# Norms of the query halves from TensorE sums, a split one-hot in the tail, and another order on VectorE and GpSimd

### What is the reference?

```python
q = (hidden_states @ Wq.T + bq).reshape(b, s, H, QD)          # H = 8, QD = 64
mu = jnp.mean(q, axis=-1, keepdims=True)
var = jnp.mean((q - mu) ** 2, axis=-1, keepdims=True)
q = (q - mu) / jnp.sqrt(var + 1e-05) * ln_g + ln_b
q0, q1 = (q[..., :HALF], q[..., HALF:])                        # HALF = 32
s0 = jnp.einsum('bshq,eq->bshe', _l2norm(q0), _l2norm(keys0))
s1 = jnp.einsum('bshq,eq->bshe', _l2norm(q1), _l2norm(keys1))
sc0, ix0 = jax.lax.top_k(s0, K)                                # K = 16 of 64
sc1, ix1 = jax.lax.top_k(s1, K)
cs = (sc0[..., :, None] + sc1[..., None, :]).reshape(b, s, H, K * K)
ci = (ix0[..., :, None] + ix1[..., None, :]).reshape(b, s, H, K * K)
fs, pos = jax.lax.top_k(cs, K)
fi = jnp.take_along_axis(ci, pos, axis=-1)
w = jax.nn.softmax(fs, axis=-1)
inner = jnp.einsum('bsd,bshkd->bshk', hidden_states, expert_down[fi])
act = jax.nn.gelu(inner, approximate=False)
out = jnp.einsum('bshk,bshko->bso', act * w, expert_up[fi])
```

### What was edited?

The norms of the halves no longer come from squares of the shifted query. With q = r·g + b (r the centred query times q_rs), the sum over a half of q² is q_rs²·sum(qc²g²) + q_rs·sum(2·qc·g·b) + sum(b²). TensorE gives the first sum from the squares it already sums (half_c gets four more columns with g²) and the second by one more matmul with the prepared weights wgb, plus a row; GpSimd puts them together in four small operations. ScalarE's squares and VectorE's reduction of them go. The prepared weights cost new setup work on VectorE, and two small loads.

In iterations 7 and later VectorE writes 8 of the 16 rows of ohlb, and ScalarE makes the other 8 with Abs and then Relu.

From iteration 2 on GpSimd makes q_rs ahead of keym, and VectorE q_r (and att_sub) ahead of the second maxima. VectorE's second pair maxima, and the attention sums and probabilities of the k=1 slot, move ahead of base; on GpSimd the token deviation of the k=1 slot moves between q_rn and q_n.

```diff
@@ GpSimd @@
+            def half_norms(t0):
+                rs = q_rs[:, :].unsqueeze(2).broadcast_to([P, H, 2])
+                gp.wait_ge(F["rq"], t0 + 1)
+                G.tensor_tensor(q_un[:, :, :].rearrange("p (c j) s -> p c j s", j=2),
+                                head_sums[:, :, 2:6].rearrange("p c (j s) -> p c j s", s=2),
+                                q_rs[:, :].rearrange("p (c j) -> p c j", j=2).unsqueeze(3).broadcast_to([P, 4, 2, 2]),
+                                ALU.mult).then_inc(F["un1"], 1)
+                gp.wait_ge(F["un1"], t0 + 1)
+                G.tensor_tensor(q_un[:, :, :], q_un[:, :, :], q_ss[:, 24:24 + HS].rearrange("p (h s) -> p h s", s=2),
+                                ALU.add).then_inc(F["un2"], 1)
+                gp.wait_ge(F["un2"], t0 + 1)
+                G.tensor_tensor(q_un[:, :, :], q_un[:, :, :], rs, ALU.mult).then_inc(F["un3"], 1)
+                gp.wait_ge(F["un3"], t0 + 1)
+                G.tensor_tensor(q_un[:, :, :], q_un[:, :, :], b_norm[:, :, :], ALU.add).then_inc(F["un4"], 1)
...
             def slot(i, k, on):
...
+                if q_on and steady(i):
+                    deviation(t0)
                 if list_on:
                     gp.wait_ge(S["lt"], tl + 1)
                     gp.wait_ge(S["second"], tl)
                     G.tensor_tensor(keym[:, :, :], key[:, :, :], keylt[:, :, :], ALU.mult).then_inc(S["mask"], 1)
                 if q_on:
-                    deviation(t0)
-                if q_on:
+                    if not steady(i):
+                        deviation(t0)
+                    half_norms(t0)
                     shifted(t0)
...
                 if q_on and k == 1:
-                    unit_halves(t0)
+                    unit_powers(t0)
                 if att and k == 0:
                     slice_weights(b)
                 if att and k == 1:
                     token_deviation(b)
+                if q_on and k == 1:
+                    unit_products(t0)
@@ VectorE @@
-            def half_squares(t0):
-                dv.wait_ge(F["sq2"], t0 + 1)
-                V.tensor_reduce(q_t2[:, :], q_sq2[:, :, :], AX, ALU.add).then_inc(F["t3"], 1)
-                dv.wait_ge(F["t3"], t0 + 1)
-                V.tensor_scalar(q_ss2[:, :], q_t2[:, :], 1e-24, None, ALU.max).then_inc(F["ss2"], 1)
+                dv.wait_ge(F["un4"], t0)
+                V.tensor_tensor(q_ss[:, :], bank[:, 384:384 + 24 + HS], sums_c[:, :], ALU.add).then_inc(F["ss"], 1)
+
+            def half_norms(t0):
+                dv.wait_ge(F["un4"], t0 + 1)
+                V.tensor_scalar(q_ss2[:, :], q_un[:, :, :].rearrange("p h s -> p (h s)"), 1e-24, None,
+                                ALU.max).then_inc(F["un"], 1)
...
                 if sc_on:
-                    V.tensor_tensor(ohlb[:, :, :], lo_t[:, :].unsqueeze(1).broadcast_to([P, LO, P]),
-                                    lo_iota[:, :, :], ALU.is_equal).then_inc(S["ohlb"], 1)
+                    nl = LD if shared_rows(i) else LO
+                    V.tensor_tensor(ohlb[:, 0:nl, :], lo_t[:, :].unsqueeze(1).broadcast_to([P, nl, P]),
+                                    lo_iota[:, 0:nl, :], ALU.is_equal).then_inc(S["ohlb"], 1)
...
+                if pair_on and sc_on and k == 1:
+                    second_pairs(tp, H // 2, H).then_inc(S["wsecond"], 1)
+                if q_on and steady(i):
+                    query_scaled(t0)
+                    if att and k == 0:
+                        att_sub(b)
                 if list_on:
                     dv.wait_ge(row_parts, 1)
                     dv.wait_ge(S["mask"], tl + 1)
                     next_eight(k, 0, HS // 2)
-                if att and k == 0:
+                if att and k == 0 and not steady(i):
                     att_sub(b)
-                if q_on:
+                if q_on and not steady(i):
                     query_scaled(t0)
+                if att and k == 1 and not sums_first:
+                    att_smax(b)
+                if list_on:
+                    next_eight(k, HS // 2, HS * 3 // 4)
                 if att and k == 0:
                     att_sum(b)
                     att_rsum(b)
                 if att and k == 1 and not sums_first:
-                    att_smax(b)
+                    att_ssum(b)
+                    att_probs(b)
                 if list_on:
-                    next_eight(k, HS // 2, HS).then_inc(S["second"], 1)
+                    next_eight(k, HS * 3 // 4, HS).then_inc(S["second"], 1)
                 if q_on and k == 0:
-                    half_squares(t0)
+                    half_norms(t0)
@@ VectorE, setup @@
+            V.tensor_tensor(q_r[:, :, :], wqg[:, :, :], b_two[:, :].unsqueeze(1).broadcast_to([D, H, DH]),
+                            ALU.mult).then_inc(setup_g, 1)
+            dv.wait_ge(setup_g, 5)
+            V.tensor_reduce(rows[:, BGB:ROWS], q_1[0:1, :, :].rearrange("p h (s d) -> p (h s) d", d=HALF), AX,
+                            ALU.add).then_inc(setup_t, 1)
...
+            V.tensor_reduce(wgb[:, :], q_r[:, :, :].rearrange("p h (s d) -> p (h s) d", d=HALF), AX,
+                            ALU.add).then_inc(setup_g, 1)
...
+            split(15, BGB, ROWS)
@@ TensorE @@
-            def query_sums(t0, bank=pM):
+            def query_sums(k, t0, bank=pM):
+                pe.wait_ge(row_parts, 3)
+                pe.wait_ge(F["ss"], t0)
+                T.matmul(bank[:, 408:408 + HS], x2T[k][:, :], wgb[:, :], start=True, stop=False)
+                row_bias(bank[:, 408:408 + HS], BGB, HS)
                 pe.wait_ge(F["sq"], t0 + 1)
-                pe.wait_ge(F["ss"], t0)
                 for c in range(4):
-                    last = T.matmul(bank[:, 384 + 2 * c:386 + 2 * c], q_sq[:, c, :], half_c[:, :], start=True, stop=True)
+                    last = T.matmul(bank[:, 384 + 6 * c:390 + 6 * c], q_sq[:, c, :], half_c[:, :], start=True, stop=True)
@@ ScalarE @@
-            def half_squares(t0):
-                ac.wait_ge(F["q1"], t0 + 1)
-                C.activation(q_sq2[:, :, :].rearrange("p l d -> p (l d)"),
-                             q_1[:, :, :].rearrange("p h d -> p (h d)"), ACT.Square).then_inc(F["sq2"], 1)
...
+            def low_distances(ts):
+                ac.wait_ge(S["t3"], ts + 1)
+                for n in range(LD, LO):
+                    last = C.activation(lo_far[:, n - LD, :], lo_t[:, :], ACT.Abs, bias=lo_minus[:, n:n + 1])
+                last.then_inc(S["far"], 1)
...
                 for n in range(2):
-                    copy(by_half(ohl, n), by_half(ohlb, n)).then_inc(S["ohl"], 1)
+                    if shared_rows(i):
+                        copy(by_half(ohl[:, 0:LD, :], n), by_half(ohlb[:, 0:LD, :], n))
+                        C.activation(by_half(ohl[:, LD:LO, :], n), by_half(lo_far[:, :, :], n), ACT.Relu,
+                                     bias=1.0, scale=-1.0).then_inc(S["ohl"], 1)
+                    else:
+                        copy(by_half(ohl[:, :, :], n), by_half(ohlb[:, :, :], n)).then_inc(S["ohl"], 1)
```

More of the change, by code:

```diff
@@ L31, in tower_program @@
     HI = E // LO
+    LD = 8
     EPS = 1e-5
@@ L52, in tower_program @@
     BQG, BLG, BOUT = 0, INNER, INNER + HM
-    ROWS = BOUT + D
+    BGB = BOUT + D
+    ROWS = BGB + HS
     ctx = ExitStack()
@@ L72, in tower_program @@
         bqcT = sb("bqcT", [P, 4])
-        half_c = sb("half_c", [P, 2])
+        half_c = sb("half_c", [P, 6])
+        g_col = sb("g_col", [P, 1])
+        b_two = sb("b_two", [P, DH])
+        b_sq = sb("b_sq", [P, DH])
+        b_half = sb("b_half", [P, 2])
+        b_norm = sb("b_norm", [P, H, 2])
+        wgb = sb("wgb", [D, HS])
+        sums_c = sb("sums_c", [P, 24 + HS])
         rest = sb("rest", [1, 2, ROWS])
@@ L157, in tower_program @@
         q_sq = sb("q_sq", [P, 4, P])
-        q_ss = sb("q_ss", [P, H])
+        q_ss = sb("q_ss", [P, 24 + HS])
+        q_un = sb("q_un", [P, H, 2])
+        q_ss2 = sb("q_ss2", [P, HS])
         q_rs = sb("q_rs", [P, H])
@@ L192, in tower_program @@
         ohlb = sb("ohlb", [P, LO, P], BF16)
+        lo_minus = sb("lo_minus", [P, LO])
+        lo_far = sb("lo_far", [P, LO - LD, P], BF16)
         ohl = sb("ohl", [P, LO, P])
@@ L209, in tower_program @@
         ids_in = sem("ids_in"); gathered0 = sem("gathered0"); gathered1 = sem("gathered1"); gathered = sem("gathered"); gathered2 = sem("gathered2")
-        logit_weight = sem("logit_weight"); row_parts = sem("row_parts")
+        logit_weight = sem("logit_weight"); row_parts = sem("row_parts"); setup_g = sem("setup_g")
         pc = sem("pc"); setup_v = sem("setup_v"); setup_p = sem("setup_p"); setup_t = sem("setup_t")
@@ L218, in tower_program @@
             "st", "mv", "t", "rs", "x2", "x2Tp", "x2T", "qc", "q", "inner", "ssp", "sq", "gate", "ss", "t2", "rq", "qr", "q1",
-            "sq2", "ss2", "t3", "rn", "qn", "qnTp", "qnT", "sc", "y")}
+            "un1", "un2", "un3", "un4", "un", "rn", "qn", "qnTp", "qnT", "sc", "y")}
```

(87 more changed lines are left out.)

6 lines of the change are left out of this document (removed).

### What did one profiled run look like?

The page is one execution under the profiler, slowest core; times in us unless marked ns, Lnnn a source line. Parts: engine busy times, 40 slices in busy tenths (PEclk is TensorE's granted clock), DMA queues, the critical chain, the costliest instruction groups (busy, mean ns, idle before and its releaser), DMA issues.

```text
span 418.3 us, 8369 instructions
## 1 busy us (share of the span) xinstructions
PE 284.7 (68%) x2678; PEld 213.4 (51%) x2683; DVE 327.9 (78%) x1452; ACT 180.9 (43%) x392; POOL 281.9 (67%) x316
## 2 busy tenths in 40 slices
PE   0978787885676877688767877887787664632451
PEld 0655554554455655566555655665566543522340
DVE  2783339367889989998999899989998889999830
ACT  1031335243344555455545554655455445442430
POOL 4575277395838784989498859885978688764410
PEclk9999998686899968966998598759896866665566
DMA  5201000000000001100110011001100110100111
GB/s 115 64 25 27 0 2 2 1 1 2 0 2 13 2 2 19 21 2 1 19 19 0 0 19 19 0 0 19 19 0 0 21 19 2 19 6 15 21 20 25
DMA packets 25361, 5.88 MB, mean 14 GB/s; under 512 B 19444, under 2 KB 24821, under 8 KB 25334
## 3 DMA queue, kind: packets, MB, share of 16 engines
q1 hardware_dynamic: 23988, 4.10, 5.6%
q0 software_dynamic: 512, 1.05, 1.0%
q10 hardware_dynamic: 834, 0.40, 0.4%
HBM read 3.44 MB, written 2.10 MB: 13 GB/s over the span
## 4 chain that ended last, share of the span: by engine, by line
DVE 26%; POOL 25%; PE 22%; issue 12%; ACT 11%; DMA 2%; POOLq 0%; DVEq 0%
POOL q_rs L373 6%; POOL keym L407 5%; ACT ohl L1247 5%; DVE best L643 4%; POOL q L377 4%; PE pT L1052 4%; POOL q_rn L394 3%; PE pB L1032 3%; DVE key L713 2%; DVE ohlb L767 2%; POOL cand L359 2%; ACT y L1327 2%; DVE ohw L759 2%; PE pQ L1065 2%; DMA h_all<-tok_dram,ids_sb 2%
## 5 line engine op out<-in xcount | busy, mean ns | idle before, releaser
L1052 PE MATMUL pT<-ohl,ohw 128*32 128x64 f32 x1024 | 49.6, 373 | 36.9 <-ACT ohl L1247 36.9
L1052 PEld LDWEIGHTS pT<-ohl,ohw 128*32 128x32 f32 x1024 | 44.5, 178 | 41.9 <-issue 28.2
L407 POOL TENSOR_TENSOR keym<-key,keylt 128x1024 f32<-128x1024 f32 x16 | 37.6, 2352 | 34.8 <-DVE keylt L652 34.8
L394 POOL TENSOR_TENSOR q_rn<-q_ss,mhalf_c 128x16 f32<-128x16 f32 x16 | 46.9, 2930 | 5.6 <-DVE q_ss L703 5.6
L1247 ACT ACTIVATE ohl<-ohlb 128x1024 f32<-128x1024 bf16 x32 | 31.9, 1045 | 33.3 <-DVE ohlb L767 33.3
L373 POOL TENSOR_TENSOR q_rs<-q_ss,mhalf_c 128x8 f32<-128x8 f32 x16 | 33.1, 2067 | 10.6 <-DVE q_ss L697 10.6
L377 POOL TENSOR_TENSOR q<-q_r,b_sb 128x512 f32<-128x512 f32 x16 | 23.1, 1444 | 24.1 <-DVE q_r L708 24.1
L1094 PE MATMUL pS<-kb,q_nT 64*128 64x128 f32 x256 | 26.0, 361 | 13.5 <-DVE q_r L708 12.8
L648 DVE MAX8 best<-keym 128x8 f32<-128x64 f32 x256 | 35.1, 209 | 0.0
L643 DVE MAX8 best<-key 128x8 f32<-128x64 f32 x256 | 33.9, 209 | 0.5 <-issue 0.5
L359 POOL TENSOR_TENSOR cand<-rel 128x128 int32<-128x128 int32 (+4 forms) x80 | 32.3, 439 | 1.3
(11 more groups left out here) (205 smaller groups left out, 779.6 us busy)
## 6 DMA issues: line engine op xcount, KB each, us to landing
scratch<-sct SPq DMA_DIRECT2D x64, 16.0 KB, 1.9
wacc<-scratch SPq DMA_DIRECT2D x16, 64.0 KB, 1.8
out_dram<-res SPq DMA_DIRECT2D x16, 64.0 KB, 1.6
wqT_sb<-ffn_wqT_dram ACTq DMA_DIRECT2D x1, 256.0 KB
wx_sb<-wx_dram SPq DMA_DIRECT2D x1, 256.0 KB
h_all<-tok_dram,ids_sb POOLq DMA_INDIRECT x16, 2.6
wout_sb<-woutT_dram SPq DMA_DIRECT2D x1, 256.0 KB
wfxT_sb<-wfxT_dram SPq DMA_DIRECT2D x1, 256.0 KB
```

The costliest lines, as they stand in the source:

```text
L394: G.tensor_tensor(q_rn[:, :], q_ss2[:, :], mhalf_c[:, :], ALU.pow).then_inc(F["rn"], 1)
L407: G.tensor_tensor(keym[:, :, :], key[:, :, :], keylt[:, :, :], ALU.mult).then_inc(S["mask"], 1)
L1052: last = T.matmul(pT[32 * j:32 * j + 32, c * GRP * LO:(c + 1) * GRP * LO], ohw[:, :, first:P:P // GRP], ohl[:, :, first:P:P // GRP].rearra ...
```

### What were the times without the change?

| what | value |
|---|---|
| time, median of 3 runs | 421.35 us (419.06 to 421.83) |
| the profiled execution: its time, its span | 420.17 us, 418.3 us |
| busy share: PE, PEld, DVE, ACT, POOL | 68%, 51%, 78%, 43%, 67% |
| chain that ended last: DVE, POOL, PE, issue, ACT | 26%, 25%, 22%, 12%, 11% |
| chain: POOL q_rs, POOL keym, ACT ohl | 6%, 5%, 5% |
| keym starts in the k=0, k=1, k=0 slot | 202.46, 222.83, 244.69 us |
| DVE ohlb, mean of 16 | 1.34 us |
| DVE second maxima of four heads (k=1 slot) | 0.56 us |
| DVE a_ssum, a_srs, a_at, a_atT (k=1 slot) | 0.21, 0.17, 0.37, 0.25 us |
| DVE idle before base, in the slot at 222.8 | 0.51 us, before q_r, ended by POOL q_rs |

### Faster or slower?

New time over old: 1.065, so slower.

The changed kernel takes 448.1 us (446.7 to 450.7, 4 runs) where the kernel before takes 420.2 us (417.6 to 421.8): 1.065 times as long, 95% interval 1.060 to 1.070. The profiled execution took 446.7 us, with a span of 444.9 us.

What follows compares the result with a forecast made beforehand. A ring through VectorE and GpSimd, VectorE busiest, was taken to bound the repeating part. Iterations lose 7 us, prologue and tail give back 2.8, so 4 us slower: 425.5 us, range 412 to 433.

Steps and rivals of the forecast that it cites:

- one ring: Repeating part: VectorE and GpSimd set the time in a loop from masked keys through candidates and token norm to next q_ss.
- Slower: Whole kernel: slower by over 1% given chance 0.46, within 1% 0.26, faster by over 1% 0.28.
- The iteration was to grow by 1.2 us: Repeating part: a 42 us iteration grows by some 1.2 us, 7 us over about six iterations.
- the masked keys were to come 2.6 us later: k=1 slot: q_rs (2.62 us) ahead of keym (2.36 us) delays masked keys about 2.6 us; q_r fills the hole.
- TensorE's clock: TensorE in the k=1 slot: the prediction gave no term for a change of clock.
- The slot of k=0 as a gain of about 0.9 us: k=0 slot: 0.7 us from removed squares and sum, about 0.5 us of a wait; about 0.9 us left.
- base 1.8 us late in the slot of k=1: VectorE, k=1 slot: base 1.8 us later than 229.93, behind later masked keys, pair maxima and attention sums.
- candc 1.2 us late: GpSimd, k=1 slot: candidates wait for base and deliver candc 1.2 us later than 233.18; keys, residual, token norm follow.
- The next q_ss 2.3 us late: After k=1: q_n (1.29 us) ahead of wn, transposed before projection; projection, q_ss and q_rs come about 2.3 us late.
- Prologue and tail as a gain of 2.8 us: Prologue: shorter path from q_rs to q_rn, 1.3 us; tail: half of ohlb on ScalarE, about 1.5 us over six tiles.
- The new setup work: Prologue, VectorE: about 4 us of new setup operations fits the 5.47 us idle.
- The strongest way to the other side: ohl copied 0.8 us, q_r 0.9 us earlier; token norm follows TensorE; about 1.5 us gained per iteration, 411 us; faster: 0.28.

### Why was the prediction right in direction and far too low in size?

**Main cause.** The three new orders cost all of it: with all of them undone, and the sums from TensorE and the split tail kept, the kernel took 418.5 us against 419.4 us of the kernel before on the same chip and 448.1 us of the changed one. Two of them weigh most. (a) q_rs ahead of keym on GpSimd: alone on the kernel before it gave 435.0 us, 1.034 times the time or some 14 us more. q_rs (1.64 us) and keym (2.35 us) share GpSimd, and VectorE's ohlb (1.22 us alone) waits until keym is done; the swap puts all three ahead of the second maxima, which begin 5.2 us behind q_ss where they began 3.5 us behind it (k=1 slots). (b) VectorE's order in the slot of k=1: with it alone undone the changed kernel took 433.1 us, 15.0 us less by the medians and 12 by the ratios. It puts base at 9.65 us behind q_ss, where it stands at 8.36 with VectorE's order old and at 7.27 in the kernel before. What hangs on base (candidates, residual, token norm, next tokens) leaves VectorE idle 2.0 us and TensorE 2.5 us, and behind that wait TensorE ran the next projections wholly or in part at half clock in three of four such slots, 1.4 us a slot on the mean. The third, q_n behind the token norm, gave back 8.9 us when undone alone. The three act on one ring: by the medians their prices, 15.4 (keym ahead of q_rs again), 15.0 and 8.9, make more than the 29.6 us that undoing all three brings; by the ratios it is 33 against 28.5 us, which is within the spread of the runs.

Point by point:

- "Slower": right, though its chance for slower by over 1% was only 0.46. "425.5 us, at most 433": wrong; 448.1. The iteration was to grow by 1.2 us and grew by 5.0, from 41.8 to 46.8. The sum has a slip too: 2.3 us less 0.9 is 1.4, not 1.2, which over six iterations would have made 427 us, still far below the time measured.
- The step that failed first: the masked keys were to come 2.6 us later, with q_r filling the hole. keym began 1.7 us later, and VectorE can't use the hole. In it stands ohlb, which has two inputs in SBUF as keym has, and waits for keym to end (3.15 us in place of 1.22). The kernel before showed such waits already: its q_rs took 2.61 to 2.64 us where ohlb had begun ahead of it, and 1.63 to 1.65 us where there was no ohlb or where q_rs had begun first. The prediction took the 2.62 us as the length of q_rs.
- The second step that failed, a term put at nothing: TensorE's clock. From TensorE's first operation on x to the next q_ss the k=1 slots of iterations 3 to 6 took a mean of 5.70 us, and 4.3 before. One of the four shows the path at full clock: behind a wait of 2.58 us the projection took 1.13 us and the path 4.24. In the next, behind 2.52 us, the granted clock was 0.50, the projection took 2.00 us and the path 5.87. So 1.4 of the 4.3 us by which this slot grew come from slow TensorE stretches; the other 2.9 are x reaching TensorE later.
- The slot of k=0 as a gain of about 0.9 us: wrong in sign for the change as a whole, 20.40 us became 21.13. With keym ahead of q_rs again, and the other two new orders kept, it is 19.62, a gain of 0.8. With all three orders undone it is 20.17, a gain of 0.2 from the sums alone, where 0.7 was counted for them. So the size came out only together with VectorE's new order.
- base 1.8 us late in the slot of k=1 and candc 1.2 us late: the direction was right. In the changed kernel it was 2.4 and 2.0 us. With keym ahead of q_rs again base came 1.83 us late (9.10 for 7.27) and candc 1.5 us, but that the first figure meets the forecast is luck: the forecast had the masked keys late, and there they are not. VectorE waits 1.06 us for q_rs instead.
- The next q_ss 2.3 us late: mis-sized. The k=1 slot grew by 4.3 us, and by 3.7 us even with keym ahead of q_rs. Not counted were VectorE's x, which took 0.94 us in place of 0.35 because q_n runs beside it, and the slow TensorE stretch behind the longer wait. In the one slot at full clock the growth was 2.6 us (24.06 for 21.45).
- Prologue and tail as a gain of 2.8 us: not found in the changed kernel, whose stretch up to iteration 3 grew by 6.6 us and whose tail stayed at 90.6 us. With the orders undone that profile has 2.6 us less ahead of iteration 3 and 1.2 us less in the tail, but it is the fastest of four executions (415.5 us); in the timed runs the difference is 0.3% with an interval that holds zero. So the gain is not shown. The new setup work did fit the idle time, as predicted: the first attention maximum began at 38.54 us and not at 38.36.
- The strongest way to the other side, the token norm following TensorE's output: it did not come about. In the k=1 slots VectorE waits 2.0 us for GpSimd's candidates before it, in every kernel with the new VectorE order.

What stays open: why much the same wait of TensorE was followed by a full clock in one slot and by slow stretches in three. So the price of the later x in a single slot can't be told ahead from these runs. Also open is why VectorE's key took 1.81 us in the k=1 slot after and 1.21 before, both times beside GpSimd's q_rn.

### What carries over to other kernels?

Before work of GpSimd is moved, list the VectorE operations that it will then stand beside, above all those that read two tiles from SBUF. Then look in the trace before whether such a pair waits, and in which order of starting: a duration that is longer in some slots than in others shows it already. Add the two durations only where it does. When an operation moves ahead of one that other engines wait for, count what the whole ring waits, not whether its own engine is kept busy: VectorE was busy 342.5 us after the change and 327.9 before, and the kernel was slower. If an engine's wait gets longer, look at what it does next: TensorE lost 1.4 us a slot by a slower clock behind its wait. Changes of order on one ring needn't have prices that add up, so measure each one alone before they are put together.

### What did the runs show of the hardware?

- ohlb (bf16, two SBUF inputs) took 1.22 us alone and 2.55 to 3.15 us where it began 0.3 to 0.9 us after GpSimd's keym, ending 1.08 us after keym in each of these slots. q_un, 0.22 us alone, took 1.20 us behind a waiting ohlb.
- GpSimd's q_rs took 1.64 us alone and 2.58 to 2.69 us where ohlb had begun 0.03 to 0.35 us ahead of it. Where q_rs began first, by 0.03 us or more, both kept their own lengths (1.64 and 1.20 to 1.25 us). There the measurement differs from the exclusive lock of which the Trainium skill speaks ("SBUF — State Buffer", section "Who interferes with whom"), and the measurement decides.
- VectorE's key also reads two tiles from SBUF. In the kernel before it took 1.21 us in the midst of GpSimd's q_rn, which took 2.97 us there and 2.91 us alone; in the changed kernel it took 1.81 us beside q_rn. The kernel before:

```profile
234.59 1.21 DVE L713 SCALAR_TENSOR_TENSOR key<-y,idx_iota 128x1024 int32<-128x1024 int32 x1
```

```profile
233.35 2.97 POOL L394 TENSOR_TENSOR q_rn<-q_ss,mhalf_c 128x16 f32<-128x16 f32 x1 [0.44 <-DVE q_ss L703]
```

- Not touched by GpSimd: ohw with one input in SBUF and one in PSUM (0.28 us a piece in all kernels), and the maxima over 64 keys: 1.11 us for eight beside idle GpSimd, and 1.10 us beside q_rs in the kernel before.
- VectorE's small x (128x128) took 0.35 us, and 0.94 us when GpSimd's q_n (1.05 us) had started 0.2 us earlier.
- TensorE's projection took 1.13 to 1.16 us at a granted clock of 1.00 (2.4 GHz) and 1.91 to 2.05 us at 0.50 (1.2 GHz).
